# New SBUF places for the tiles that TensorE reads, in a graph attention kernel on eight cores

## The chip, the cores and the metric

One Trainium2 chip (trn2), all 8 NeuronCores. Each core works on its own 16 graphs; the cores exchange nothing. The metric is the device time of the slowest core in microseconds (us), as the median of several executions. The profile is of one execution, on its slowest core.

## The reference

The input `x` is (128 graphs, 128 nodes, 384 features), `adj` is (128, 128, 128) of zeros and ones. Two attention layers run one behind the other, then a residual sum and a norm without learned parameters:

```python
for l in range(2):
    m_left  = einsum('bsh,oh->bso', h, W_left[l])
    m_right = einsum('bsh,oh->bso', h, W_right[l])
    u_left  = einsum('bih,bjh->bij', h, m_left)  / sqrt(384)
    u_right = einsum('bih,bjh->bij', h, m_right) / sqrt(384)
    u = where(j >= i, u_left, u_right)        # the reference writes this with masks of adj
    p = exp(u) * adj
    attention = p / (p.sum(axis=2) + 1e-10)
    h_lin = einsum('bsh,oh->bso', h, W_lin[l]) + b_lin[l]
    h = relu(layer_norm(attention @ h_lin) * ln_a[l] + ln_b[l])
out = layernorm(x + h)
```

## The kernel before

**Units.** A core's 16 graphs are four quads of four graphs, so that one row of columns is 4 x 128 = 512. A layer of a quad is a unit; the eight units run in the order of `UNITS`: (layer 0, quad 0), (0, 1), (0, 2), (1, 0), (0, 3), (1, 1), (1, 2), (1, 3). They are called u0 to u7 here.

**Three passes.** Every operand of a product is kept as two fp32r tiles, a high part (`_hi`) and a rest (`_lo`). A product is three matmuls into one accumulation: high x high, high x low, low x high (`three_passes`, L440 to L442; `sides` of u0 has them at L476, L479 and L482). Each matmul has its own load of a stationary tile of 128 x 128 (an LDWEIGHTS; engine PEld in the profile), so 1176 matmuls come with 1176 loads.

**Four kinds of product in a unit**, each with the sum over 384 features in three chunks:

- `sides`: six groups of 9 matmuls. Stationary: a block of `ws_hi` or `ws_lo` (the left and right weights). Moving: `h_hi` or `h_lo`, 512 columns. In u7 the groups are halves: twelve groups of 9 with 256 columns.
- `linear`: per graph 9 matmuls. Stationary: `h`. Moving: `wl_hi` or `wl_lo`, 384 columns.
- `scores`: per graph 9 matmuls. Stationary: `h`. Moving: `g_hi` or `g_lo` (what `sides` gave, split again), 256 columns.
- `context`: per graph 3 matmuls (L535 to L537, in a few places L542 to L549). Stationary: `p_hi` or `p_lo` (the attention weights). Moving: `lin_hi` with two more columns (386), `lin_lo` (384), `lin_hi`.

**Order.** Each engine's order is written out by hand. TensorE takes for u0 to u6: the six groups of `sides`, with the `context` of the unit before in between; `linear` of graphs 0 and 1; `scores` of four graphs; `linear` of graphs 2 and 3. u7 has an order of its own. ScalarE makes the high parts (L642 `g_hi`, L652 `lin_hi`, L670 `p_hi`), VectorE the rests of `g` (L820) and `p` (L869), the masks and the norms, GpSimd the rests of `h` and of `lin` and the masks from `adj`. `scores` of a unit wait for `g_lo`; `context` waits for `p_lo` and `lin_lo`.

**Places.** `sb(name, shape)` takes SBUF in the order of the calls, each tile behind the one before, rounded up to 32 bytes. The first tile, `ws_hi`, begins at byte 16512 of each partition (128 modulo 512). The starts of all blocks that one matmul reads lie whole multiples of 512 bytes apart inside `ws`, `wl`, `h`, `p`, `g` and `lin_lo`: 128 fp32 columns are 512 bytes, 384 are 1536. In `lin_hi` a graph's row has 386 columns, 1544 bytes, so graph b lies 8b bytes further modulo 512.

Adding up the sizes gives these starts modulo 512 before the change: `ws` 128, `wl` 128, `h` 192, `p` 256, `g` 384, `lin_lo` 256, `lin_hi` 192 + 8b (even units) or 224 + 8b (odd units).

Of the kernel before, what the change touches and what calls it, by code (L numbers as in the profile page):

```python
# [25 lines left out]
P = 128  # L26
QB = 4


def gnn_attention_resnorm_kernel(nc, x_nat, x0_t, x_t, adj_pair, w0_blocks, w1_side, w_lin_t, rows, cols, out):  # L30
    fp32, fp32r, bf16, i32 = mybir.dt.float32, mybir.dt.float32r, mybir.dt.bfloat16, mybir.dt.int32
    ALU, ACT = mybir.AluOpType, mybir.ActivationFunctionType

    B, S, H = x_nat.shape
    L = w_lin_t.shape[0]
    NQ = B // QB
    HC = H // P
    QS = QB * S
    NG = 2 * HC
    RING = 4  # L40
    BW = 32
    NB = P // BW
    HX = H + 2
    NM = 3
    WARM_UP, WARM_BETWEEN = 10, 3
    assert S == P and L == 2 and B % QB == 0 and NQ >= 4 and H % P == 0 and QS == 512

    INV_TEMPER = float(1.0 / np.float32(np.sqrt(H)))
# [16 lines left out]
    def quad(u):  # L65
        return UNITS[u][1]

    def is_unit(u, l=None):
        return 0 <= u < NU and (l is None or layer(u) == l)
# [21 lines left out]
    def path_count(u, b, gpsimd):  # L91

        return sum(by_gpsimd(v, c) == gpsimd for v in range(u + 1) if layer(v) == 1 for c in range(QB) if (v, c) <= (u, b))
# [43 lines left out]
    def soft_part_of(u, b):  # L137
        return next(i for i, bs in enumerate(soft_parts(u)) if b in bs)

    ctx = ExitStack()  # L140
    with ctx:
        def sb(name, shape, dt=fp32):
            return ctx.enter_context(nc.sbuf_tensor(name, shape, dt))
# [2 lines left out]
            return ctx.enter_context(nc.semaphore(name))  # L146


        ws_hi = sb("ws_hi", [P, L, 2, HC, H], fp32r)
        ws_lo = sb("ws_lo", [P, L, 2, HC, H], fp32r)  # L150
        wl_hi = sb("wl_hi", [P, L, HC, H], fp32r)
        wl_lo = sb("wl_lo", [P, L, HC, H], fp32r)


        row_tab = sb("row_tab", [P, 4, H])
        b_lin = [row_tab[:, 0, :], row_tab[:, 1, :]]
        a_row, b_row = row_tab[:, 2, :], row_tab[:, 3, :]
        col_tab = sb("col_tab", [P, 2, HC])
        use_right = sb("use_right", [P, QB, S], i32)
        exponents = sb("exponents", [P, 2, QB])  # L160
        warm = sb("warm", [P, 512], bf16)


        bias_hi, bias_lo = sb("bias_hi", [P, H], fp32r), sb("bias_lo", [P, H], fp32r)
        row_mean = sb("row_mean", [P, S], fp32r)


        def pair(name, shape, dt=fp32):
            return [sb(f"{name}{n}", shape, dt) for n in range(2)]

        h32 = pair("h32_", [P, HC, QS])
        h_hi, h_lo = pair("h_hi", [P, HC, QS], fp32r), pair("h_lo", [P, HC, QS], fp32r)
        lin_hi, lin_lo = pair("lin_hi", [P, QB, HX], fp32r), pair("lin_lo", [P, QB, H], fp32r)
        p_hi, p_lo = pair("p_hi", [P, QB, S], fp32r), pair("p_lo", [P, QB, S], fp32r)
        y = pair("y", [P, QB, HX])
        stat, mv = pair("stat", [P, QB, 6]), pair("mv", [P, QB, 2])
        sd, eps_s, den, k_ln = (pair(n, [P, QB]) for n in ("sd", "eps_s", "den", "k_ln"))
# [1 line left out]
        stat_o, mv_o = pair("stat_o", [P, QB, 9]), pair("mv_o", [P, QB, 2])  # L179
        rstd_o, nb_o = (pair(n, [P, QB]) for n in ("rstd_o", "nb_o"))  # L180
        nb_ln = pair("nb_ln", [P, QB])


        g_hi = sb("g_hi", [P, HC, QB, 2 * S], fp32r)
        g_lo = sb("g_lo", [P, HC, QB, 2 * S], fp32r)
        lin32 = sb("lin32", [P, QB, H])
        masks = [sb(f"masks{n}", [P, 2, QS]) for n in range(NM)]
        adj_nat = sb("adj_nat", [P, QS])
        z_t = sb("z_t", [P, NB, HC, QB, BW])
        x_res = sb("x_res", [P, QB, H])  # L190

        ps_r = ctx.enter_context(nc.psum_tensor("ps_r", [P, RING, QB, S], fp32))
        ps_u = ctx.enter_context(nc.psum_tensor("ps_u", [P, QB, 2 * S], fp32))
# [24 lines left out]
        def ctx_bank(b):  # L218
            return ps_c[:, b % 2, :]
# [78 lines left out]
        def soft_count(u, i):  # L298

            return u + i + 1  # L300
# [42 lines left out]
        def _(sp):  # L343
# [10 lines left out]
            def load_x(u):  # L354
                if u >= 2:

                    sp.wait_ge(h_hi_done, HC * (u - 1))
                    wait_h_lo(sp, u - 2, HC - 1)
                sp.dma_start(h32[u % 2][:, :, :].rearrange("p c n -> p (c n)"), x_t[quad(u), :, :]).then_inc(xt_loaded[quad(u)], 16)

            def load_masks(q):
                if q >= 1:
                    sp.wait_ge(mask_done, q)
                if q >= NM:
                    sp.wait_ge(p_full_done, UNIT_OF[1, q - NM] + 1)
                sp.dma_start(masks[q % NM][:, 1, :], adj_pair[q, :, 1, :]).then_inc(adj_loaded, 16)
                sp.dma_start(adj_nat[:, :], adj_pair[q, :, 0, :]).then_inc(adj_loaded, 16)
# [13 lines left out]
            def move_blocks(u):  # L381

                v = UNIT_OF[1, quad(u)]
                sp.wait_ge(h_hi_done, HC * (v - 1))
                wait_h_lo(sp, v - 2, HC - 1)
                sp.wait_ge(turned, QB * (before(u, 0) + 1))
                for a in range(NB):
                    for f in range(NB):
                        sp.dma_start(h32_blocks(v)[BW * f:BW * (f + 1), a, :, :, :],
                                     z_t[BW * a:BW * (a + 1), f, :, :, :]).then_inc(z_moved, 16)  # L390
# [18 lines left out]
            for u in range(NU):  # L409
# [4 lines left out]
                if is_unit(u + 2, 0):  # L414
                    load_x(u + 2)
                if is_unit(u + 2, 0) and quad(u + 2) < NM:
                    load_masks(quad(u + 2))
                if is_unit(u - 1, 0):
                    move_blocks(u - 1)
                if is_unit(u + 1, 0) and quad(u + 1) >= NM:  # L420
                    load_masks(quad(u + 1))
# [16 lines left out]
        def _(pe):  # L438
# [82 lines left out]
            def context(u, b):  # L521

                s = u % 2
                if u == 0 and b == 0:
                    pe.wait_ge(pads_done, 1)
                part = soft_count(u, soft_part_of(u, b))
                if u == LAST and b >= 2:
                    pe.wait_ge(act_z_done, path_count(u, b - 2, True))
                elif QB * u + b >= 2:
                    pe.wait_ge(y_done, QB * u + b - 1)  # L530
                o, ps, lins = ctx_bank(b)[:, 0:HX], (p_hi[s][:, b, :], p_lo[s][:, b, :]), (lin_hi[s][:, b, :], lin_lo[s][:, b, :])
                if (u, b) != (LAST - 1, 0) and u < LAST:
                    pe.wait_ge(p_lo_done, part)
                    pe.wait_ge(lin_lo_done, QB * u + b + 1)
                    pe.matmul(o, ps[0], lins[0], start=True, stop=False)  # L535
                    pe.matmul(o[:, 0:H], ps[0], lins[1], start=False, stop=False)  # L536
                    pe.matmul(o, ps[1], lins[0], start=False, stop=True).then_inc(ctx_done, 1)  # L537
                else:

                    pe.wait_ge(p_hi_done, part)  # L540
                    pe.wait_ge(lin_hi_done, QB * u + b + 1)
                    pe.matmul(o, ps[0], lins[0], start=True, stop=False)  # L542
                    if u == LAST and b >= 2:
                        pe.wait_ge(lin_lo_last_done, b - 1)
                    else:
                        pe.wait_ge(lin_lo_done, QB * u + b + 1)
                    pe.matmul(o[:, 0:H], ps[0], lins[1], start=False, stop=False)
                    pe.wait_ge(p_lo_done, part)
                    pe.matmul(o, ps[1], lins[0], start=False, stop=True).then_inc(ctx_done, 1)  # L549
# [5 lines left out]
            for u in range(LAST):  # L555
                for k in groups(u):
                    sides(u, k)
                    for b in context_after(u - 1, k):
                        context(u - 1, b)
                linear(u, 0)  # L560
                linear(u, 1)
                for b in range(QB):
                    scores(u, b)
                linear(u, 2)
                linear(u, 3)
# [3 lines left out]
            sides(u, 0)  # L569
            sides(u, 1)  # L570
            context(v, 0)
            context(v, 1)
            sides(u, 2)
            context(v, 2)
# [221 lines left out]
        def _(dve):  # L796
# [198 lines left out]
            for n in range(2):  # L995
                nc.vector.memset(lin_hi[n][:, :, H:H + 1].bitcast(fp32), 1.0)
                last = nc.vector.memset(lin_hi[n][:, :, H + 1:HX].bitcast(fp32), 0.0)
            last.then_inc(pads_done, 1)
# [316 lines left out]
```

## Time and profile before

| what | value |
|---|---|
| median of three runs | 224.44 us (223.34 to 224.55) |
| time of the profiled execution | 224.55 us |
| its span, first to last instruction, core 0 | 222.5 us |
| spans of the other cores | 220.1 to 221.2 us |
| TensorE matmul busy | 209.9 us, 94% of the span |
| VectorE, ScalarE, GpSimd busy | 159.7, 112.3, 106.3 us |

The profiled execution's time is 2.05 us longer than its span. A matmul's duration in the profile holds its way through the array, so that the durations of two neighbours overlap; what a matmul costs in a full stream is the distance from its start to the start of the next. That distance is called its spacing here. The times of the views count from the first instruction.

### The profile page before, as it was taken

What the parts mean: (1) busy time and instruction counts of PE and PEld (TensorE: products, weight loads), DVE (VectorE), ACT (ScalarE), POOL (GpSimd) and SP (SyncE); (2) the same over time, 40 slices, a digit from 0 to 9 for tenths busy, and PEclk for the clock granted to TensorE, in tenths of its full rate; (3) what the DMA queues carried; (4) which work ended last, traced back from release to release, by engine and by line L of the source; (5) the groups of instructions that cost most, each with busy time, mean ns of one, the idle gap of its engine ahead of it and who ended that gap; (6) DMA issues with size and microseconds to landing.
All of it is one profiled execution on the core that took longest, in us unless ns stands there. A gap on an engine that the chain in (4) does not pass through costs nothing.

```text
span 222.5 us, 3333 instructions; the slowest of 8 cores (220.1 to 222.5 us)
## 1 busy us (share of the span) xinstructions
PE 209.9 (94%) x1176; PEld 186.6 (84%) x1176; DVE 159.7 (72%) x357; ACT 112.3 (50%) x208; POOL 106.3 (48%) x117
## 2 busy tenths in 40 slices
PE   7899999999999999999999999999999999999920
PEld 2488998899888998899888997899888998999910
DVE  0647686459652696559689974759679986999994
ACT  2546825450546615550468217881468327762761
POOL 2008455355181723254139681265039754397941
PEclk9999999999999999999999999999999999999985
DMA  5996950300135002250123000900121035120033
GB/s 162 263 314 204 249 202 0 97 0 1 42 79 165 4 0 62 65 159 0 44 75 121 1 0 3 283 0 0 42 76 28 0 74 213 49 95 0 0 141 141
DMA packets 11264, 19.22 MB, mean 86 GB/s; under 512 B 1776, under 2 KB 8816, under 8 KB 11248
## 3 DMA queue, kind: packets, MB, share of 16 engines
q1 hardware_dynamic: 10960, 18.62, 27.8%
q10 hardware_dynamic: 288, 0.39, 0.8%
q8 instruction: 9, 0.15, 0.3%
q14 instruction: 7, 0.06, 0.1%
HBM read 12.72 MB, written 3.15 MB: 71 GB/s over the span
## 4 chain that ended last, share of the span: by engine, by line
PE 77%; DVE 13%; issue 3%; ACT 2%; DMA 2%; POOLq 0%; POOL 0%; DVEq 0%; ACTq 0%
PE ps_r L442 17%; PE ps_r L440 17%; PE ps_r L441 17%; PE ps_u L440 4%; PE ps_u L442 4%; PE ps_u L441 4%; PE ps_c L535 2%; PE ps_r L476 2%; PE ps_c L537 2%; DMA z_t<-w_blocks 2%; PE ps_c L536 2%; PE ps_r L479 2%; PE ps_r L482 2%; DVE stat_o L967 2%; DVE y L959 1%
## 5 line engine op out<-in xcount | busy, mean ns | idle before, releaser
L820 DVE TENSOR_TENSOR g_lo<-ps_r,g_hi 128x512 fp32r<-128x512 f32 (+1 forms) x54 | 33.4, 627 | 34.9 <-ACT g_hi L642 34.7
L1165 POOL TENSOR_TENSOR lin_lo<-lin,lin_hi 128x384 fp32r<-128x384 f32 x30 | 29.6, 1001 | 52.1 <-ACT lin_hi L652 52.1
L442 PE MATMUL ps_r<-h_hi,ws_lo 128*128 128x512 f32 (+1 forms) x144 | 52.5, 364 | 0.0
L440 PE MATMUL ps_r<-h_hi,ws_hi 128*128 128x512 f32 (+1 forms) x144 | 52.4, 364 | 0.0
L441 PE MATMUL ps_r<-h_lo,ws_hi 128*128 128x512 f32 (+1 forms) x144 | 52.3, 363 | 0.0
L642 ACT ACTIVATE g_hi<-ps_r 128x512 fp32r<-128x512 f32 (+1 forms) x54 | 29.3, 548 | 27.6 <-PE ps_r L442 20.6
L1160 POOL TENSOR_TENSOR h_lo<-h,h_hi 128x512 fp32r<-128x512 f32 x21 | 28.8, 1384 | 21.0 <-ACT h_hi L611 21.0
L652 ACT ACTIVATE lin_hi<-lin 128x384 fp32r<-128x384 f32 x31 | 15.5, 524 | 35.6 <-DVE lin L831 35.6
L442 PE MATMUL ps_r<-wl_hi,h_lo 128*128 128x384 f32 x96 | 32.3, 336 | 0.0
L441 PE MATMUL ps_r<-wl_lo,h_hi 128*128 128x384 f32 x96 | 32.2, 336 | 0.0
L440 PE MATMUL ps_r<-wl_hi,h_hi 128*128 128x384 f32 x96 | 32.2, 336 | 0.0
L442 PEld LDWEIGHTS ps_r<-h_hi,ws_lo 128*128 128x128 f32 x144 | 27.0, 188 | 4.5
L441 PEld LDWEIGHTS ps_r<-h_lo,ws_hi 128*128 128x128 f32 x144 | 27.1, 188 | 3.6
L440 PEld LDWEIGHTS ps_r<-h_hi,ws_hi 128*128 128x128 f32 x144 | 27.0, 188 | 3.5
L440 PE MATMUL ps_u<-g_hi,h_hi 128*128 128x256 f32 x96 | 26.9, 280 | 0.0
L441 PE MATMUL ps_u<-g_lo,h_hi 128*128 128x256 f32 x96 | 26.6, 277 | 0.0
L442 PE MATMUL ps_u<-g_hi,h_lo 128*128 128x256 f32 x96 | 26.6, 277 | 0.0
L440 PEld LDWEIGHTS ps_u<-g_hi,h_hi 128*128 128x128 f32 x96 | 18.0, 188 | 0.4 <-DVE g_lo L820 0.4
L441 PEld LDWEIGHTS ps_r<-wl_lo,h_hi 128*128 128x128 f32 x96 | 18.0, 188 | 0.1
L440 PEld LDWEIGHTS ps_r<-wl_hi,h_hi 128*128 128x128 f32 x96 | 18.0, 188 | 0.1
L442 PEld LDWEIGHTS ps_u<-g_hi,h_lo 128*128 128x128 f32 x96 | 18.1, 188 | 0.0
L441 PEld LDWEIGHTS ps_u<-g_lo,h_hi 128*128 128x128 f32 x96 | 18.0, 188 | 0.0
(99 smaller groups left out, 378.3 us busy)
## 6 DMA issues: line engine op xcount, KB each, us to landing
h<-z_t SPq DMA_DIRECT2D x64, 48.0 KB, 1.9
h<-x_t SPq DMA_DIRECT2D x3, 768.0 KB, 7.5
x_res<-x_nat SPq DMA_DIRECT2D x3, 768.0 KB, 6.3
out<-y SPq DMA_DIRECT2D x2, 768.0 KB, 4.1
y<-w_lin_t SPq DMA_DIRECT2D x2, 576.0 KB, 6.9
masks<-adj_pair SPq DMA_DIRECT2D x4, 256.0 KB, 4.0
adj_nat<-adj_pair SPq DMA_DIRECT2D x4, 256.0 KB, 4.9
h<-x_t SPq DMA_DIRECT2D x3, 256.0 KB, 5.6
```

Source lines behind the costliest of these rows:

```text
L440: pe.matmul(out_ap, a_hi, b_hi, start=first, stop=False)
L441: pe.matmul(out_ap, a_hi, b_lo, start=False, stop=False)
L442: return pe.matmul(out_ap, a_lo, b_hi, start=False, stop=last)
L476: pe.matmul(o, a_hi, b_hi, start=c == 0, stop=False)
L479: pe.matmul(o, a_lo, b_hi, start=False, stop=False)
L482: last = pe.matmul(o, a_hi, b_lo, start=False, stop=c == HC - 1)
L535: pe.matmul(o, ps[0], lins[0], start=True, stop=False)
L642: nc.scalar.activation(g_hi[:, m, bs.start:bs.stop, side * S:(side + 1) * S], group_bank(u, k, bs), ACT.Copy).then_inc(g_hi_done, 1)
L652: nc.scalar.activation(lin_hi[u % 2][:, b, 0:H], lin_sum(u, b), ACT.Copy).then_inc(lin_hi_done, 1)
L820: nc.vector.tensor_tensor(g_lo[at], group_bank(u, k, bs), g_hi[at].bitcast(fp32), ALU.subtract).then_inc(g_lo_done, 1)
L1160: nc.gpsimd.tensor_tensor(split_chunk(h_lo, u, c), h32_chunk(u, c), split_chunk(h_hi, u, c).bitcast(fp32), ALU.subtract).then_inc(h_lo_don ...
L1165: nc.gpsimd.tensor_tensor(lin_lo[u % 2][:, b, :], lin32[:, b, :], lin_hi[u % 2][:, b, 0:H].bitcast(fp32), ALU.subtract).then_inc(lin_lo_do ...
```

## The change

Tiles are allocated in another order, with unused gaps between them, and a graph's row of `lin_hi` becomes 400 columns wide (1600 bytes) in place of 386. No instruction is added, dropped or put elsewhere, and no shape that an engine works on changes.

```diff
+    HS = 400
+    START = dict(ws=320, wl=192, h=0, p=0, g=192, lin_hi=192, lin_lo=192)
...
+        SBUF_BASE = 16512
+        used = [SBUF_BASE]
+
+        def spare(name, start):
+            gap = (start - used[0]) % 512
+            if gap:
+                sb(name, [P, gap // 4])
+            used[0] = start
+
+        spare("spare_ws", START["ws"])
         ws_hi = sb("ws_hi", [P, L, 2, HC, H], fp32r)
         ws_lo = sb("ws_lo", [P, L, 2, HC, H], fp32r)
+        spare("spare_wl", START["wl"])
         wl_hi = sb("wl_hi", [P, L, HC, H], fp32r)
         wl_lo = sb("wl_lo", [P, L, HC, H], fp32r)
+        spare("spare_h", START["h"])
         row_tab = sb("row_tab", [P, 4, H])
...
         h32 = pair("h32_", [P, HC, QS])
         h_hi, h_lo = pair("h_hi", [P, HC, QS], fp32r), pair("h_lo", [P, HC, QS], fp32r)
-        lin_hi, lin_lo = pair("lin_hi", [P, QB, HX], fp32r), pair("lin_lo", [P, QB, H], fp32r)
+        spare("spare_p", START["p"])
         p_hi, p_lo = pair("p_hi", [P, QB, S], fp32r), pair("p_lo", [P, QB, S], fp32r)
...
+        spare("spare_g", START["g"])
         g_hi = sb("g_hi", [P, HC, QB, 2 * S], fp32r)
         g_lo = sb("g_lo", [P, HC, QB, 2 * S], fp32r)
+        spare("spare_lin_lo", START["lin_lo"])
+        lin_lo = pair("lin_lo", [P, QB, H], fp32r)
+        spare("spare_lin_hi", START["lin_hi"])
+        lin_hi = pair("lin_hi", [P, QB, HS], fp32r)
...
-                o, ps, lins = ctx_bank(b)[:, 0:HX], (p_hi[s][:, b, :], p_lo[s][:, b, :]), (lin_hi[s][:, b, :], lin_lo[s][:, b, :])
+                o, ps, lins = ctx_bank(b)[:, 0:HX], (p_hi[s][:, b, :], p_lo[s][:, b, :]), (lin_hi[s][:, b, 0:HX], lin_lo[s][:, b, :])
```

The small tables, `y`, `warm`, the bias tiles and the statistics move behind `x_res`. The distance from the stationary tile's start to the moving tile's start, modulo 512, per kind of product:

| kind | before | after |
|---|---|---|
| `sides` | 64 | 192 |
| `linear` | 448 | 192 |
| `scores` | 192 | 192 |
| `context`, `lin_lo` | 0 | 192 |
| `context`, `lin_hi`, even units | 448 + 8b | 192 + 64b |
| `context`, `lin_hi`, odd units | 480 + 8b | 448 + 64b |

The last row after the change follows from 4 x 1600 bytes, which is 12.5 x 512.

## Rows read from the trace of the kernel before

**Rows 1.** The page: span; busy time, share and instructions of TensorE and VectorE.

```profile
span 222.5 us, 3333 instructions; the slowest of 8 cores (220.1 to 222.5 us)
PE 209.9 (94%) x1176; PEld 186.6 (84%) x1176; DVE 159.7 (72%) x357; ACT 112.3 (50%) x208; POOL 106.3 (48%) x117
```

**Rows 2.** The page: the chain that ended last, by engine.

```profile
PE 77%; DVE 13%; issue 3%; ACT 2%; DMA 2%; POOLq 0%; POOL 0%; DVEq 0%; ACTq 0%
```

**Rows 3.** Busy time by stretch: u1, u6, then the two parts of u7.

```profile
core 0: us, PE busy (x) PEld busy (x) DVE busy (x) ACT busy (x) POOL busy (x), PEclk, DMA share, GB/s
32.40:57.30 24.90, 24.90 (x140) 22.64 (x139) 16.33 (x33) 10.22 (x20) 11.01 (x11) 1.00 0.07 22
...
157.60:182.90 25.30, 25.30 (x140) 22.86 (x139) 21.74 (x45) 13.32 (x24) 14.48 (x14) 1.00 0.19 43
...
197.30:210.70 13.40, 13.32 (x99) 12.82 (x97) 12.65 (x41) 6.81 (x19) 11.78 (x14) 1.00 0.01 1
```

**Rows 4.** Timeline of TensorE in u3: start, duration. `scores`, then the first of `linear`.

```profile
100.30 0.28 PE L441 MATMUL ps_u<-g_lo,h_hi 128*128 128x256 f32 x1
...
103.82 0.28 PE L442 MATMUL ps_u<-g_hi,h_lo 128*128 128x256 f32 x1
103.93 0.33 PE L440 MATMUL ps_r<-wl_hi,h_hi 128*128 128x384 f32 x1
```

**Rows 5.** The same, u7: one run of 18 `sides` with 256 columns.

```profile
197.27 0.28 PE L440 MATMUL ps_r<-h_hi,ws_hi 128*128 128x256 f32 x1
...
199.39 0.34 PE L542 MATMUL ps_c<-lin_hi,p_hi 128*128 128x386 f32 x1
```

**Rows 6.** The same, 18 of `linear` later than rows 4: the next `sides` matmul.

```profile
107.05 0.39 PE L440 MATMUL ps_r<-h_hi,ws_hi 128*128 128x512 f32 x1
```

**Rows 7.** The same, u4: one run of 27 `sides` with 512 columns.

```profile
115.37 0.39 PE L440 MATMUL ps_r<-h_hi,ws_hi 128*128 128x512 f32 x1
...
121.32 0.40 PE L442 MATMUL ps_r<-h_hi,ws_lo 128*128 128x512 f32 x1
121.56 0.34 PE L440 MATMUL ps_r<-wl_hi,h_hi 128*128 128x384 f32 x1
```

**Rows 8.** The same, u6: `scores` behind a wait, up to the next `linear`.

```profile
176.07 0.39 PE L440 MATMUL ps_u<-g_hi,h_hi 128*128 128x256 f32 x1
176.30 0.28 PE L441 MATMUL ps_u<-g_lo,h_hi 128*128 128x256 f32 x1
...
179.71 0.34 PE L440 MATMUL ps_r<-wl_hi,h_hi 128*128 128x384 f32 x1
```

**Rows 9.** Groups by shape: count, busy us, mean ns; idle time before.

```profile
L535 PE MATMUL ps_c<-lin_hi,p_hi 128*128 128x386 f32 x27 | 9.3, 346 | 0.4 <-issue 0.2 <-ACT y L682 0.2
...
L536 PE MATMUL ps_c<-lin_lo,p_hi 128*128 128x384 f32 x27 | 9.1, 336 | 0.0
```

**Rows 10.** Timeline of VectorE in u4, with idle time before.

```profile
118.26 0.69 DVE L820 TENSOR_TENSOR g_lo<-ps_r,g_hi 128x512 fp32r<-128x512 f32 x1 [0.48 <-ACT g_hi L642]
...
124.85 0.68 DVE L820 TENSOR_TENSOR g_lo<-ps_r,g_hi 128x512 fp32r<-128x512 f32 x1
```

**Rows 11.** Timeline of TensorE: its waits in u4 and at u5's first `context`.

```profile
125.28 0.28 PE L442 MATMUL ps_u<-g_hi,h_lo 128*128 128x256 f32 x1
125.58 0.38 PE L440 MATMUL ps_u<-g_hi,h_hi 128*128 128x256 f32 x1
...
136.12 0.40 PE L442 MATMUL ps_r<-h_hi,ws_lo 128*128 128x512 f32 x1
136.74 0.41 PE L535 MATMUL ps_c<-lin_hi,p_hi 128*128 128x386 f32 x1 [0.23 <-issue]
```

**Rows 12.** The chain that ended last, in order of time, from 168 us.

```profile
168.14 0.61 ACT g_hi L642
...
187.75 0.41 PE ps_c L535
...
197.47 0.45 DVE lin L831
```

More of the change, by code:

```diff
@@ L157, in gnn_attention_resnorm_kernel @@
         a_row, b_row = row_tab[:, 2, :], row_tab[:, 3, :]
[L158 to L165, printed above, removed]
         def pair(name, shape, dt=fp32):
@@ L172, in gnn_attention_resnorm_kernel @@
         h_hi, h_lo = pair("h_hi", [P, HC, QS], fp32r), pair("h_lo", [P, HC, QS], fp32r)
-        lin_hi, lin_lo = pair("lin_hi", [P, QB, HX], fp32r), pair("lin_lo", [P, QB, H], fp32r)
+        spare("spare_p", START["p"])
         p_hi, p_lo = pair("p_hi", [P, QB, S], fp32r), pair("p_lo", [P, QB, S], fp32r)
+        spare("spare_g", START["g"])
+        g_hi = sb("g_hi", [P, HC, QB, 2 * S], fp32r)
+        g_lo = sb("g_lo", [P, HC, QB, 2 * S], fp32r)
+        spare("spare_lin_lo", START["lin_lo"])
+        lin_lo = pair("lin_lo", [P, QB, H], fp32r)
+        spare("spare_lin_hi", START["lin_hi"])
+        lin_hi = pair("lin_hi", [P, QB, HS], fp32r)
+        lin32 = sb("lin32", [P, QB, H])
+        masks = [sb(f"masks{n}", [P, 2, QS]) for n in range(NM)]
+        adj_nat = sb("adj_nat", [P, QS])
+        z_t = sb("z_t", [P, NB, HC, QB, BW])
+        x_res = sb("x_res", [P, QB, H])
+        use_right = sb("use_right", [P, QB, S], i32)
+        warm = sb("warm", [P, 512], bf16)
+        bias_hi, bias_lo = sb("bias_hi", [P, H], fp32r), sb("bias_lo", [P, H], fp32r)
+        row_mean = sb("row_mean", [P, S], fp32r)
         y = pair("y", [P, QB, HX])
@@ L181, in gnn_attention_resnorm_kernel @@
         nb_ln = pair("nb_ln", [P, QB])
[L184 to L190, printed above, removed]
+        col_tab = sb("col_tab", [P, 2, HC])
+        exponents = sb("exponents", [P, 2, QB])
         ps_r = ctx.enter_context(nc.psum_tensor("ps_r", [P, RING, QB, S], fp32))
```

## The prediction

> **What bounds the kernel now.** I read the page first. TensorE's matmuls cover 94% of the span [rows 1] and the chain that ended last runs through TensorE for 77% of it, through VectorE for 13% [rows 2]. By stretch [rows 3], TensorE is busy for all 24.90 us of u1 while VectorE works 16.33; in u6 VectorE has 21.74 of 25.30, and in the late part of u7 12.65 of 13.40. So the matmul stream is the bound in most units, and VectorE shares the bound in some. The granted clock is 1.00 in all three stretches: the upper of the two levels, 2.4 GHz.
>
> The second reading is the spacing of matmuls, in streams where nothing waits. `scores` of u3 (32 from 100.30 to 103.93) take 113.4 ns each for 256 columns [rows 4]. `sides` of u7 have 256 columns too: 18 from 197.27 to 199.39, 117.8 ns each [rows 5]. `linear`, 384 columns: 18 from 103.93 to 107.05, 173.3 ns [rows 4, 6]. `sides` of u4, 512 columns: 26 from 115.37 to 121.32, 228.8 ns [rows 7]. One column a cycle at 2.4 GHz is 106.7, 160.0 and 213.3 ns, so each matmul carries an excess: 6.7 ns in `scores`, 11.1 in the `sides` of 256 columns, 13.3 in `linear`, 15.5 in the `sides` of 512. The reader is to see that rows 4 and rows 5 hold the same shape and differ by 4.4 ns; and that `scores` is the one kind whose moving tile already lies 192 bytes past its stationary one. The load of the next stationary tile runs beside the current moving tile, and within a kind both keep their places modulo 512, so a clash of the two reads by place is a reading that fits.
>
> **The change, part by part.** *Spare tiles and the new order* issue nothing. *Operands of VectorE, ScalarE and GpSimd* move with them; shapes and row pitches stay, except that ScalarE's writes and GpSimd's and VectorE's reads of `lin_hi` go at a pitch of 1600 bytes. I cost these at nothing: each such instruction touches one run of 384 columns, and GpSimd and ScalarE are busy for less than half of u1 [rows 3], so some ns more in them lie beside TensorE. In the late part of u7 there is no such cover; 1% of VectorE's 12.65 us there would be 0.13 us either way. No DMA and no wait is added or moved.
>
> *`scores`* keep the distance of 192: nothing.
>
> *`sides`, `linear`, and the `lin_lo` matmul of `context`* go from 64, 448 and 0 to 192. The trace has 192 at 256 columns alone, so what it gives at 384 and 512 is bounded by two readings of the rows. Reading A: the excess at 192 is the 6.7 ns of `scores` whatever the columns. That saves 4.4 ns at 256, 6.6 at 384, 8.8 at 512. Reading B: the clash is a fixed 4.4 ns a matmul, and the rest of the excess grows with the columns for another reason: 4.4 at all three. Neither is nearer, so I take the middle, 4.4, 5.5 and 6.6 ns.
>
> *What of this is on the path.* A faster matmul counts only where TensorE sets the pace. In u4 VectorE runs without a gap from 118.26, where it takes up `g_lo` after waiting 0.48 us, to the `g_lo` at 124.85 [rows 10] for which TensorE's start at 125.58 waited; the next wait, at 136.74, is again for VectorE's work [rows 11]. The matmuls from 118.3 to 136.7 therefore buy longer waits and no time. The chain leaves TensorE at 168.14 in the same way, comes back at 187.75 and goes to VectorE for good at 197.47 [rows 12]. What is late next in these stretches is VectorE's chain of norms, mask and `p_lo`.
>
> Left are 11 to 118.3, 136.7 to 168 and 187.75 to 197.47. By the program's order these hold: `sides` of 512, u0 to u3 48 + 3 x 54 = 210 (u0's first six are cold or waiting), u4 9 + 9 + 9 + 13 = 40, u5 36, u6 36: 322. `linear`: 4 x 36 in u0 to u3, 36 in u5, 18 in u7: 198. `sides` of 256 in u7: 27. `lin_lo` of `context`: 26. Sum: 322 x 6.6 = 2.13 us, 198 x 5.5 = 1.09, 27 x 4.4 = 0.12, 26 x 5.5 = 0.14; together 3.5 us. By reading B it is 573 x 4.4 = 2.5 us; by reading A 2.83 + 1.31 + 0.12 + 0.17 = 4.4 us.
>
> *`lin_hi` of `context`* gets distances of 192 + 64b and 448 + 64b, so that of eight cases only one has 192. Its first matmul now lasts 346 ns against 336 for `lin_lo` [rows 9], with some waits in it. Two such matmuls for each of the 26: 52 x 10 ns bounds this by 0.5 us either way; I take nothing, as the new places are spread over all distances like the old ones.
>
> **Forecast.** Against the profiled execution's 224.55 us (0.1 us over the median of the runs, 224.44): 224.55 - 3.5 = 221.0 us, with 220.1 to 222.0 by readings A and B.
>
> **Rivals.**
>
> *1. The place is not what makes the difference.* For it: in u6 the same `scores`, at the same places, run behind the wait at 176.07 with 29 from 176.30 to 179.71, 117.6 ns each [rows 8], just as the `sides` of 256 columns do. So 192 does not ensure the short spacing, and something in how the stream was entered decides as well. Against it: `scores` of u3 run short throughout, and no stretch of `sides` that I read does. If the distance does nothing, the time stays at 224.4 us. The Trainium skill, page "TensorE: Matmul & The Clock Gate", section "What happens when you issue a matmul", speaks for this rival: TensorE has two independent SBUF read ports, and loading the next weights takes no read bandwidth from the running matmul, so that no distance could matter. By that rule the trace agrees in rows 8 and disagrees in rows 4 against rows 5. Chance 0.17.
>
> *2. Slower: 192 suits 256 columns and harms the longer tiles.* With 512 columns the moving tile reads on long after the load, and the place where the two meet may fall worse. The nearest price: the last `sides` matmul before `linear`, whose next stationary tile is `h`, at distance 0, takes 121.56 - 121.32 = 240 ns [rows 7], 11 over its neighbours. It decides once the longer kinds' spacing rises at all; if the 322 `sides` and 198 `linear` on the path each took 7 ns more, two thirds of that price, it is 520 x 7 = 3.6 us: 228.2 us. Against it: nothing in the trace has 192 slower than another distance. Chance 0.11.
>
> *3. More than `scores` show.* If the excess of 6.7 ns in `scores` belongs to the load, which at 256 columns has only 113 ns for itself, the longer kinds could lose more. The end is no excess at all: 322 x 15.5 + 198 x 13.3 + 27 x 11.1 + 26 x 13.3 = 8.3 us, 216.3 us. Half way between reading A and that end is 6.3 us, 218.2 us. Against it: `scores` themselves keep 6.7. Chance 0.10. The same page, section "Back-to-back issue gap", gives N / 2.4 + 2.5 ns for a matmul of N columns by itself; the estimate from it would be 573 x 2.5 = 1.4 us above that end, 217.7 us, which no row here shows for this type.
>
> **How the numbers follow.** The forecast has 0.62. The range takes it, rival 1 and half of rival 3: 218.5 to 224.7 us. Half of rival 3 (0.05) and rival 2 (0.11) stay outside. About 0.5% (1.1 us) is what a measurement of this kernel can tell from no change. Faster: the forecast and rival 3, 0.72. Same: rival 1, 0.17. Slower: rival 2, 0.11. A forecast that comes true by half, with some streams entered as in rows 8, gives 222.8 us and is still faster.
>
> **What would show it.** Right: spacing of `sides` at 512 near 222 ns in place of 228.8, of `linear` near 168 in place of 173.3, of `sides` at 256 near 113.4; `scores` unchanged; the waits of rows 11 longer by some tenths of a us; u1 near 24.5 us in place of 24.9. Reading A or B shows by 220 or 224.4 ns at 512. Rival 1 shows as spacings unchanged, rival 2 as `sides` over 229 ns, rival 3 as `sides` below 220. The prediction is wrong in its path if the spacings fall and the span does not, with TensorE's waits grown in u1 to u3; it is wrong in its side costs if instructions of VectorE or ScalarE on the moved tiles last longer.

## The result and the profile after

The median of four runs is 226.92 us (226.81 to 227.11), against 224.31 us (223.34 to 224.55) for four runs of the kernel before: a ratio of 1.0114, with a 95% interval of 1.0085 to 1.0143. The change makes the kernel slower by 2.6 us. The profiled execution took 227.11 us with a span of 225.0 us, on core 5. In some executions several cores ran at a lower granted clock (0.86 on cores 4 to 7 in `sides_at_0`): ratios leave these out, and are not given where hardly any others are left, and spacings are read from cores at the full clock.

The page of the kernel after: span, busy times, the chain by engine, and one group of GpSimd.

```profile
span 225.0 us, 3333 instructions; the slowest of 8 cores (222.6 to 225.0 us)
PE 212.1 (94%) x1176; PEld 187.2 (83%) x1176; DVE 159.7 (71%) x357; ACT 112.0 (50%) x208; POOL 108.6 (48%) x117
...
PE 77%; DVE 13%; issue 3%; ACT 2%; DMA 2%; POOLq 0%; POOL 0%; DVEq 0%; ACTq 0%
...
L1179 POOL TENSOR_TENSOR lin_lo<-lin,lin_hi 128x384 fp32r<-128x384 f32 x30 | 31.8, 1073 | 50.4 <-ACT lin_hi L666 50.4
```

The chain has the shares of before [rows 2]; TensorE is busy 2.2 us longer than in [rows 1]. No other engine stands in its way: the one side cost is GpSimd's, whose `lin_lo` reads `lin_hi` at the pitch of 1600 bytes and lasts 1073 ns in place of 1001, off the path (GpSimd has 0% of the chain).

Busy time by stretch after: u1, u6, and the late part of u7. Columns as in [rows 3].

```profile
32.95:58.26 25.31, 25.31 (x139) 22.85 (x139) 15.99 (x34) 9.96 (x19) 11.30 (x11) 1.00 0.07 22
160.05:185.32 25.27, 25.27 (x139) 22.66 (x139) 21.56 (x45) 13.12 (x24) 14.60 (x14) 1.00 0.19 41
199.78:213.41 13.63, 13.49 (x100) 12.83 (x99) 12.85 (x41) 6.79 (x19) 12.02 (x14) 1.00 0.00 1
```

u1 lasts 25.31 us in place of 24.90, TensorE busy throughout, at the same granted clock of 1.00 (2.4 GHz). u6 lasts 25.27, as before on that core; on five of the eight cores it took about 25.15 before. So the loss lies mostly in some units. The spacings say why. Timeline of TensorE after: start, duration, engine, line, operation.

```profile
101.50 0.28 PE L454 MATMUL ps_u<-g_hi,h_hi 128*128 128x256 f32 x1
...
105.74 0.34 PE L454 MATMUL ps_r<-wl_hi,h_hi 128*128 128x384 f32 x1
...
108.92 0.40 PE L454 MATMUL ps_r<-h_hi,ws_hi 128*128 128x512 f32 x1
...
117.34 0.39 PE L454 MATMUL ps_r<-h_hi,ws_hi 128*128 128x512 f32 x1
...
123.64 0.34 PE L454 MATMUL ps_r<-wl_hi,h_hi 128*128 128x384 f32 x1
...
126.75 0.28 PE L454 MATMUL ps_u<-g_hi,h_hi 128*128 128x256 f32 x1
...
127.32 0.28 PE L456 MATMUL ps_u<-g_hi,h_lo 128*128 128x256 f32 x1
127.54 0.39 PE L454 MATMUL ps_u<-g_hi,h_hi 128*128 128x256 f32 x1
...
138.15 0.39 PE L456 MATMUL ps_r<-h_hi,ws_lo 128*128 128x512 f32 x1
138.85 0.42 PE L549 MATMUL ps_c<-lin_hi,p_hi 128*128 128x386 f32 x1 [0.31 <-issue]
...
199.78 0.28 PE L454 MATMUL ps_r<-h_hi,ws_hi 128*128 128x256 f32 x1
...
201.84 0.34 PE L556 MATMUL ps_c<-lin_hi,p_hi 128*128 128x386 f32 x1
```

Four things are to be seen.

1. `sides` with 512 columns got slower: 27 of them from 117.34 to 123.64 take 6.30 us, 233.3 ns each, against 6.19 us for the 27 of [rows 7], 229.3 each.
2. `scores` of u3 got slower, though their distance is unchanged: 36 from 101.50 to 105.74 are 117.8 ns each, against 113.4 in [rows 4]. The trace shows the same in u1, u2, u3 and u5 on all eight cores, and 113.3 in u4 and u6 where nothing waits. In u0 four cores have the long spacing, and one core had it before.
3. `linear` behind them takes 18 matmuls from 105.74 to 108.92, 176.7 ns each, against 173.3 [rows 4, 6]; in u4, from 123.64 to 126.75, it still takes 172.8.
4. `sides` with 256 columns (u7) got faster, as forecast: 18 from 199.78 to 201.84 are 114.4 ns each, against 117.8 in [rows 5].

The waits that the prediction left off the path are there: TensorE starts at 127.54 and at 138.85 behind VectorE's work, as in [rows 11]. In u4 the slower `sides` use up part of the first wait.

Unit by unit, from the start of the first `sides` (in u0 of the seventh, where the full stream begins) to the start of the next unit's, the two profiled executions differ by 0.25 us in u0, 1.36 in u1 to u3 together, 0.10 in u4, 0.52 in u5, -0.06 in u6 and 0.07 from u7 on. These sum to 2.24 us. On every core u1 to u3 take 74.6 us before and 76.0 after. The other 0.26 us of the 2.5 between the spans lies ahead of u0's full stream, where TensorE still waits for its first tiles; that stream begins between 8.7 and 10.9 us before and between 8.8 and 11.2 after, by core, so this part is no sign of the change. A unit such as u3 is made up like this: `sides` 0.20 us, `scores` 0.14, its two halves of `linear` 0.04 and 0.06.

### The profile page after: what moved, and what is told of

It is laid out like the page before. It is cut to its first block, busy times and chain, and to the rows that moved or that the text cites. A ratio compares the mean times of both kernels' runs of the same rounds, so it can differ in the third digit from the quotient of the medians.

```text
span 225.0 us, 3333 instructions; the slowest of 8 cores (222.6 to 225.0 us)
## 1 busy us (share of the span) xinstructions
PE 212.1 (94%) x1176; PEld 187.2 (83%) x1176; DVE 159.7 (71%) x357; ACT 112.0 (50%) x208; POOL 108.6 (48%) x117
## 4 chain that ended last, share of the span: by engine, by line
PE 77%; DVE 13%; issue 3%; ACT 2%; DMA 2%; POOLq 0%; POOL 0%; DVEq 0%; ACTq 0%
PE ps_r L456 17%; PE ps_r L454 17%; PE ps_r L455 17%; PE ps_u L454 4%; PE ps_u L456 4%; PE ps_u L455 4%; PE ps_c L549 2%; PE ps_r L490 2%; DMA z_t<-w_blocks 2%; PE ps_c L551 2%; PE ps_c L550 2%; PE ps_r L493 2%; PE ps_r L496 2%; DVE stat_o L981 2%; DVE y L973 2%
## 5 line engine op out<-in xcount | busy, mean ns | idle before, releaser
L1179 POOL TENSOR_TENSOR lin_lo<-lin,lin_hi 128x384 fp32r<-128x384 f32 x30 | 31.8, 1073 | 50.4 <-ACT lin_hi L666 50.4
```

What stands on the lines that cost most here:

```text
L1179: nc.gpsimd.tensor_tensor(lin_lo[u % 2][:, b, :], lin32[:, b, :], lin_hi[u % 2][:, b, 0:H].bitcast(fp32), ALU.subtract).then_inc(lin_lo_do ...
```

## The experiments

Places are the values of `START` (bytes modulo 512) and the pitch `HS` of `lin_hi`. "Distance" is from the stationary tile's start to the moving tile's. Three kinds of cause stood against each other: the distance of each kind of product, the absolute place or order of the tiles, and a condition that a stream inherits from what ran just ahead of it. All kernels that compute the result are made from the changed one, with its order of allocation; "the old places" below are those of `old_places`, the first run. Ratios are against the kernel before on the same chip; its medians there were 224.4 to 224.7 us. Where a spacing of `sides` is called a mean, it is taken from start to start inside the runs of 9 to 27 matmuls; by that measure the kernel before has 229.3 ns and the changed one 233.3.

### Is it the new order, or the absolute place?

`old_places`: the changed kernel's order of allocation, with the old distances.

```diff
-    HS = 400
+    HS = 386
-    START = dict(ws=320, wl=192, h=0, p=0, g=192, lin_hi=192, lin_lo=192)
+    START = dict(ws=128, wl=128, h=192, p=256, g=384, lin_hi=192, lin_lo=256)
```

> The changed kernel's new order of tiles, with all starts modulo 512 and the pitch of lin_hi as before the change. Theories A and B: spacings as before (229, 173 to 175, 113.4 ns) and 224.4 us. Theory D: 226.9 us.

Measured: 224.75 us, ratio 1.0005 [0.9978, 1.0032]; from u1 on every kind of product has its old spacing. The order, the spare tiles and the small tables' new home cost nothing that shows.

`shifted`: the old distances, with every tile 192 bytes lower.

```diff
+    START = dict(ws=448, wl=448, h=0, p=64, g=192, lin_hi=0, lin_lo=64)
```

> All distances as before the change, every tile that TensorE reads shifted by the same 192 bytes down, so that h starts at 0 as in the changed kernel. Theories A and B: nothing changes, 224.5 us, sides 229 ns, scores 113.3. Theory C (absolute place): scores at 117.7 ns in several units, 225 us or more.

Measured: 224.65 us, ratio 1.0014 [0.9989, 1.0039]; old spacings from u1 on. (In u0 five cores have the long `scores`, against one in the kernel before and in `old_places`.) A common shift of all places does not matter. What the change lost, it lost by relative places.

### The distance by itself

`sweep`: streams of 24 equal matmuls, each with its load, begun with TensorE idle; 16 distances in steps of 32 bytes, at 256, 384 and 512 columns.

> This kernel leaves out the whole computation: it copies x to the output and meanwhile runs streams of 24 equal matmuls (fp32r, stationary 128x128, moving 256, 384 or 512 columns), each from an idle engine, at 16 distances from stationary to moving tile in steps of 32 bytes; a second moving tile 256 bytes further repeats every second distance. Theory A (the cost depends on distance and length together): at 256 columns distance 192 near 113.4 ns and 64 near 117.8; at 512 columns distance 64 near 229 and 192 near 233; at 384 columns 192 and 448 both 173 to 177; the second moving tile the same as the first at equal distance. Theory B (only how a stream was entered decides, not the distance): one spacing for each length at all distances, as every stream is entered alike. Theory C (the absolute place matters, not the distance): the second moving tile gives another pattern by distance than the first.

Timeline of TensorE in `sweep`, core 0: start and duration of each stream. The stationary tiles `st_a`, `st_c`, `st_g`, `st_k`, `st_o` lie 0, 64, 192, 320 and 448 bytes ahead of `mov_zero`.

```profile
23.15 3.10 PE L102 MATMUL ps<-mov_zero,st_c 128*128 128x256 f32 x24 [0.20 <-DVE ping L97]
...
36.40 3.01 PE L102 MATMUL ps<-mov_zero,st_g 128*128 128x256 f32 x24 [0.20 <-DVE ping L97]
...
49.52 3.09 PE L102 MATMUL ps<-mov_zero,st_k 128*128 128x256 f32 x24 [0.20 <-DVE ping L97]
...
62.77 3.01 PE L102 MATMUL ps<-mov_zero,st_o 128*128 128x256 f32 x24 [0.20 <-DVE ping L97]
...
143.76 5.75 PE L102 MATMUL ps<-mov_zero,st_a 128*128 128x512 f32 x24 [0.20 <-DVE ping L97]
...
155.77 5.78 PE L102 MATMUL ps<-mov_zero,st_c 128*128 128x512 f32 x24 [0.20 <-DVE ping L97]
...
179.94 5.86 PE L102 MATMUL ps<-mov_zero,st_g 128*128 128x512 f32 x24 [0.20 <-DVE ping L97]
```

Two streams of one length differ by 23 spacings, of which the first few are still irregular: 0.08 to 0.09 us at 256 columns is some 4 ns a matmul. At 256 columns, 192 is shorter than 64; at 512 columns it is longer, and 0 is the shortest. Distances 64 and 320, and 192 and 448, give the same: what counts is the distance modulo 256. Spacings from start to start in the steady part of each stream, in ns, over all cores, by distance modulo 256:

| columns | 0 | 32 | 64 | 96 | 128 | 160 | 192 | 224 |
|---|---|---|---|---|---|---|---|---|
| 256 | 120.0 | 116.7 to 117.8 | 117.8 | 120.0 | 118.7 | 117.3 or 118.7 | 113.3 (once 117.8) | 118.3 |
| 384 | 173.3 | 173.3 | 173.3 | 176.7 | 175.5 to 176.0 | 173.3 | 173.3 to 176.7 | 173.3 |
| 512 | 226.7 | 233.3 | 228.9 | 233.3 | 232.4 | 234.3 | 233.3 | 233.3 |

Read for the change: `sides` went from 228.9 to 233.3, `linear` from 448 to 192, which is no change, and `sides` of 256 columns from 117.8 to 113.3.

`entry`: the same streams, begun behind a leading matmul of 128 to 512 columns in place of an idle engine.

> This kernel leaves out the whole computation too: streams of 24 equal matmuls at two distances for each length (256: 192 and 64; 384: 192 and 448; 512: 192 and 64), each behind one leading matmul of 128 to 512 columns at distance 0, or none. Theory A: the spacing of the later matmuls is the same whatever led. Theory B: at a fixed distance and length two or more spacings occur, 113.4 and 117.8 ns at 256 columns, 173.3 and 176.7 at 384, chosen by the length of the leader, and each lasts to the end of the stream.

Timeline of TensorE in `entry`, core 0: a leader, then 24 matmuls at distance 192; leaders of 384 and 448 columns.

```profile
46.49 0.44 PE L102 MATMUL ps<-mov_zero,st_a 128*128 128x384 f32 x1 [0.20 <-DVE ping L94]
46.77 2.99 PE L99 MATMUL ps<-mov_zero,st_g 128*128 128x256 f32 x24
...
53.43 0.47 PE L102 MATMUL ps<-mov_zero,st_a 128*128 128x448 f32 x1 [0.20 <-DVE ping L94]
53.74 2.90 PE L99 MATMUL ps<-mov_zero,st_g 128*128 128x256 f32 x24
```

The same 24 matmuls take 2.99 or 2.90 us, in their steady part 117.8 or 113.3 ns each, by what ran one matmul ahead, and a stream that has settled keeps its spacing to its end. Which leader gives which differs from core to core. At 384 columns and distance 192 or 448 it is 173.3, 174.7 or 176.7; at 512 columns and 192 always 233.3; at 512 and 64 it is 228.9 in 98 of 104 streams and 233.3 in six; at 256 and 64 always 117.8. So 192 has two conditions at 256 and 384 columns, as [rows 8] hinted.

`entry_more`: the same for other distances, and the streams of `sweep` with the moving tile 64 bytes further.

> This kernel leaves out the whole computation: streams as in the entry run, at 512 columns distance 0, 384 columns distances 0, 64 and 224, 256 columns distance 32; then, from a moving tile 64 bytes further, distances 0, 64, 128 and 192 at each length. Theory A: one spacing for each pair, as the sweep gave it (226.7; 173.3; 116.7). Theory B: two or more for some pair. Theory C: the moving tile at 64 gives other spacings than the sweep at equal distances; else 120.0, 117.8, 119.0, 113.3 at 256 columns and 226.7, 228.9, 232, 233.3 at 512.

Measured: 512 columns at distance 0 always 226.7 to 227.4, 384 columns at 0, 64 and 224 always 173.3, whatever led; with the moving tile at another place the spacings of the table for each distance, but for one of eight streams at 256 columns and 64 (113.3) and one at 128 (120.0). The idea that the moving tile's own place decides fell here; some distances have one condition only.

### One part at a time, in the kernel

`sides_alone`: the old places with `sides` alone at 192.

```diff
-    START = dict(ws=128, wl=128, h=192, p=256, g=384, lin_hi=192, lin_lo=256)
+    START = dict(ws=0, wl=128, h=192, p=256, g=384, lin_hi=192, lin_lo=256)
```

> All places as before the change, but the weights of sides moved so that sides alone have the distance 192. Theory A (own distance and length): sides of 512 columns 233.3 ns in place of 229, linear and scores as before: 322 x 4.4 ns = 1.4 us on the path, 226.1 us. Theory B (sides also set how linear and scores are entered): besides, scores go to 117.7 and linear to 176.5 ns in u1, u2, u3 and u5, 36 x 4.4 + 36 x 2.5 ns = 0.25 us in each, 227.1 us. If linear or context is the one that sets the entry, scores stay at 113.3.

Measured: ratio 1.0041 [0.9996, 1.0086], 0.9 us, which by the time alone is not quite clear of no change. The spacings are: `sides` 233.2 ns in the mean, `scores` 113.3 in u0 to u3 and u5 on every core. The 512 columns alone carry part of the loss, and leave `scores` there as they were.

`sides_at_64`: the changed kernel with `sides` put back.

```diff
-    START = dict(ws=320, wl=192, h=0, p=0, g=192, lin_hi=192, lin_lo=192)
+    START = dict(ws=448, wl=192, h=0, p=0, g=192, lin_hi=192, lin_lo=192)
```

> The changed kernel with the weights of sides alone moved, so that sides have the distance 64 again as before, and linear, scores and context keep 192. Theory A: sides of 512 columns go from 233.3 back to 229 ns (378 of them x 4.4 = 1.7 us less), those of 256 columns from 113.4 to 117.8 (108 x 4.4 = 0.5 us more, much of it beside VectorE's work); scores and linear stay as in the changed kernel; time near 225.7 us. Theory B: what sides do also sets how linear and scores are entered, so that scores return to 113.4 ns and linear to 173.3 in u1 to u3 and u5 as well; time near 224.4 us. Theory D (the new order of the tiles or the 400-column pitch costs the time): 226.9 us, as the changed kernel.

Timeline of TensorE in `sides_at_64`: 18 `sides` of u3, then its `scores`.

```profile
92.63 0.40 PE L454 MATMUL ps_r<-h_hi,ws_hi 128*128 128x512 f32 x1
...
96.77 0.34 PE L549 MATMUL ps_c<-lin_hi,p_hi 128*128 128x386 f32 x1
...
100.45 0.28 PE L454 MATMUL ps_u<-g_hi,h_hi 128*128 128x256 f32 x1
...
104.69 0.34 PE L454 MATMUL ps_r<-wl_hi,h_hi 128*128 128x384 f32 x1
```

`sides` are back, 4.14 us for 18, 230 ns each; `scores` still take 4.24 us for 36, 117.8 ns each. The time is 225.51 us, ratio 1.0031 [1.0001, 1.0061]. So there are two losses, and undoing the one leaves the other. (In time this is just clear of no change; the spacings are plain.)

`linear_alone` (`wl` to 384: distance 192), `context_alone` (`lin_hi` and `lin_lo` to 448, `HS` 400: distances of 192 as in the change) and `linear_context` (both), each on the old places:

```diff
+    START = dict(ws=128, wl=384, h=192, p=256, g=384, lin_hi=192, lin_lo=256)   # linear_alone
+    START = dict(ws=128, wl=128, h=192, p=256, g=384, lin_hi=448, lin_lo=448)   # context_alone
+    START = dict(ws=128, wl=384, h=192, p=256, g=384, lin_hi=448, lin_lo=448)   # linear_context
```

> All places as before the change, but linear alone has the distance 192 in place of 448. By the sweep these two are the same distance modulo 256, so theory A and B both give no change in what linear costs in a given state. Theory A: 224.7 us, the scores at 113.3 ns. If the place of linear sets the entry (theory B, entry by linear): scores at 117.7 ns in u1 to u3 and u5, 4 x 36 x 4.4 ns = 0.6 us or more, 225.3 us.

> All places as before the change, but context alone as in the change: lin_lo at distance 192, lin_hi at a pitch of 1600 bytes. Theory A: only context's own matmuls change, 0.2 us at most either way, 224.7 us, the scores at 113.3 ns. If context sets the entry of linear and scores in u1 to u3 and u5, where it comes right before linear (theory B, entry by context): scores at 117.7 and linear at 176.5 ns there, 225.7 us.

> All places as before the change, but linear and context both as in the change, sides and scores left. Each of the two by itself left the scores at 113.3 ns in u1 to u3. If the pair sets the entry (theory B, entry by what runs before scores): scores at 117.7 ns in most of u1 to u5, as with sides at 64 in the changed kernel, and the time like that run's, near 225.4 us. If the absolute start of the tiles matters (theory C), which the changed kernel shifts by 192 bytes for h: scores stay at 113.3 ns and the time at 224.7 us.

Measured: `linear_alone` has the spacings of before from u1 on (profiled execution 224.60 us); 448 and 192 are one distance modulo 256. `context_alone`: `scores` 113.3 from u1 to u3 and in u5, `sides` 229.7 in the mean against 229.3, profiled execution 225.28 us. `linear_context`: 224.72 us, ratio 1.0020 [0.9989, 1.0050], `scores` 113.3 in u1 to u3 and u5 on every core. The last is the telling one: it has the same four distances within its kinds as `sides_at_64`, and yet its `scores` are short. Timeline of TensorE in `linear_context`, core 2, `scores` of u3 and the next `linear`:

```profile
98.06 0.28 PE L454 MATMUL ps_u<-g_hi,h_hi 128*128 128x256 f32 x1
...
102.16 0.33 PE L454 MATMUL ps_r<-wl_hi,h_hi 128*128 128x384 f32 x1
```

That is 4.10 us for 36, 113.9 ns each, against 4.24 above. What differs is how the tiles of one kind lie against those of the next: in `linear_context` `p`, `lin_lo` and `lin_hi` lie 64 bytes further past `h` than in the changed kernel, where `p` begins level with `h` modulo 512. In the kernel before, `p` lies 64 bytes past `h` too. `linear_context` also has the pitch of 1600 bytes: that pitch costs no time that shows.

`sides_at_0`: the old places with `ws=192`, `sides` at distance 0.

> All places as before the change, but sides have the distance 0, which the sweep shows as the shortest at 512 columns (226.7 ns) and the longest at 256 (120.0). Theory A: 322 x 2.2 ns = 0.7 us less on the path, in u7 27 x 2.2 ns = 0.06 us more: 224.0 us, below the kernel before. Theory B: the same, if scores stay at 113.3 ns; up to 1 us more, 225.0 us, if sides at 0 send linear and scores into the longer spacing.

Measured on cores 0 to 3: `sides` 228.7 ns in the mean, `sides` of 256 columns about 119, spans of 220.3 to 223.0 us, about like before.

### The condition that scores and linear inherit

`changed_context_64_higher`: the changed kernel with the tiles of `context` (`p`, `lin_hi`, `lin_lo`) 64 bytes higher. All distances within the kinds stay those of the change.

```diff
-    START = dict(ws=320, wl=192, h=0, p=0, g=192, lin_hi=192, lin_lo=192)
+    START = dict(ws=320, wl=192, h=0, p=64, g=192, lin_hi=256, lin_lo=256)
```

> The changed kernel with the tiles of context 64 bytes higher, so that p begins 64 past h again; every kind keeps the distance of the change. Theory E: scores back to 113.3 and linear to 174 ns in u1, u2, u3 and u5, sides stay at 233.3: 1.0 us less than the changed kernel, 225.9 us. Theory A: 226.9 us as the changed kernel, scores at 117.7 ns there.

Timeline of TensorE: `scores` of u3, the next `linear`, the next `sides`.

```profile
100.72 0.28 PE L454 MATMUL ps_u<-g_hi,h_hi 128*128 128x256 f32 x1
...
104.82 0.33 PE L454 MATMUL ps_r<-wl_hi,h_hi 128*128 128x384 f32 x1
...
107.94 0.39 PE L454 MATMUL ps_r<-h_hi,ws_hi 128*128 128x512 f32 x1
...
112.13 0.34 PE L549 MATMUL ps_c<-lin_hi,p_hi 128*128 128x386 f32 x1
```

`scores` are back at 113.9 ns and `linear` at 173.3, while 18 `sides` still take 4.19 us, 232.8 ns each. The time is 225.99 us, ratio 1.0071 [1.0050, 1.0093], 0.9 us under the changed kernel. So in the changed kernel the longer `scores` come from where `context` lies against the other tiles, not from their own places.

`context_64_lower`: the reverse on the old places, `p` level with `h`.

```diff
-    START = dict(ws=128, wl=128, h=192, p=256, g=384, lin_hi=192, lin_lo=256)
+    START = dict(ws=128, wl=128, h=192, p=192, g=384, lin_hi=128, lin_lo=192)
```

> All places as before the change, but the three tiles of context (p, lin_lo, lin_hi) all 64 bytes lower modulo 512: every kind keeps its own distance, and p begins level with h in place of 64 past it. Theory E (the crossing from sides to context and from context to linear sets the spacing that linear and scores then take): scores at 117.7 ns and linear longer in u1, u2, u3 and u5, 0.16 to 0.25 us in each, 225.4 us. Theory A (own distances alone): no change, 224.7 us, scores 113.3 ns.

Measured: 224.90 us, ratio 1.0018 [0.9996, 1.0040]. `scores` went to 117.7 on all cores in u2 only, and part of `linear` to 176.4. The cure holds, its reverse only in part: with the old distances `p` level with `h` is not enough.

`chains`: a unit's order without gaps and without `context`: 18 like `sides` at distance 0 or 64, 18 like `linear` at each of 16 distances, 36 like `scores` at 192, 18 like `linear`, all twice.

> This kernel leaves out the whole computation: chains of 18 matmuls like sides (distance 0 or 64), 18 like linear at one of 16 distances, 36 like scores at 192, 18 like linear again, with no gap inside a chain, each chain twice. Theory E': scores take 113.3 or 117.7 ns by what ran just before them, the same in both repeats and on most cores, and each length of linear keeps its own; with linear at 64 behind sides at 0 scores at 117.7 as in sides_0_linear_64, and some other distance gives sides 226.7, linear 173.3 and scores 113.3. If which spacing the scores take is chance, repeats and cores differ at every distance.

Timeline of TensorE in `chains`, core 0, `sides` at distance 0: `linear` at distance 0 (`wl_a`), then at 64 (`wl_c`).

```profile
24.53 3.31 PE L107 MATMUL ps<-wl_a,h_all 128*128 128x384 f32 x18
27.68 4.24 PE L109 MATMUL ps<-g_all,h_all 128*128 128x256 f32 x36
...
54.42 3.28 PE L107 MATMUL ps<-wl_c,h_all 128*128 128x384 f32 x18
57.54 4.40 PE L109 MATMUL ps<-g_all,h_all 128*128 128x256 f32 x36
```

The same 36 `scores` take 4.24 or 4.40 us (113.3 or 117.8 ns from start to start) by where the `linear` tile ahead of them lies. Behind `sides` at 0 this is settled in all 16 cases (8 cores, twice): `linear` at 0, 32 and 128 leaves 113.3, at 64, 96, 160, 192 and 224 it leaves 117.8. Behind `sides` at 64 it reads otherwise: `linear` at 192, the pairing of the kernel before, leaves 113.3 in 16 of 16, at 64 in none, at 160 in 10. So the spacing of `scores` depends on `linear` ahead of them and on `sides` ahead of that. `sides` at 64 show a second condition of their own here: with `linear` at 192 or 448, 19 of 32 runs of them take 233.3 ns in place of 228.9.

### A better version?

`sides_0_linear_64` (old places with `ws=192`, `wl=256`), `sides_0_linear_0` (`ws=192`, `wl=192`) and `sides_0_linear_0_context_64_lower` (the same with `p=192, lin_hi=128, lin_lo=192`) put the long tiles at distances of the table with one condition only.

> All places as before the change, but sides at distance 0 (226.7 ns at 512 columns by the sweep) and linear at 64 (173.3 ns). Theory A: 322 x 2.2 ns + 198 x 0.8 ns = 0.9 us less on the path, u7's sides of 256 columns 27 x 2.2 ns = 0.06 us more: 223.6 us, faster than before by 0.4%. Theory B: the same less what the scores lose where they are entered in the longer spacing, at most 0.16 us a unit: up to 224.4 us.

> All places as before the change, but sides and linear both at distance 0, which in the chains gave 226.7, 173.3 and then scores at 113.3 ns on every core. Theory E holds in the kernel: scores at 113.3 ns in all units, linear 173.3, sides of 512 columns 227 ns; 322 x 1.5 to 2.2 ns and 198 x 0.8 ns less, 27 x 2 ns more: 0.6 to 0.8 us less than before, 223.8 us. If context in between upsets it, scores at 117.7 ns in u1 to u3 and u5 and 224.5 us or more.

> The same with the tiles of context 64 bytes lower, so that p begins level with h. Scores at 113.3 and linear at 173.3 ns again if linear at 0 takes the same spacing whatever the crossing was: 223.8 us. If the crossing decides: scores at 117.7 ns in some of u1 to u5, 224.5 us.

Measured: `sides_0_linear_64` 224.82 us, ratio 1.0017 [0.9988, 1.0046]: `sides` 228.3 in the mean and `linear` 173.2 to 173.4, but `scores` 117.7 in u0 to u3 and u5 on all cores, as `chains` shows for `linear` at 64. `sides_0_linear_0`: 224.50 us, ratio 0.9997 [0.9973, 1.0021]; with `context` lower 224.54, ratio 0.9992 [0.9969, 1.0014]. In both, `scores` are at 113.3 in u0 to u3 and u5 on all cores, as `chains` shows for `linear` at 0; the first two kernels differ in the place of `linear`'s tiles alone, so here that place decides what `scores` take. Timeline of TensorE in `sides_0_linear_0`: 27 `sides` of u6, then 18 `sides` of 256 columns in u7.

```profile
166.16 0.39 PE L454 MATMUL ps_r<-h_hi,ws_hi 128*128 128x512 f32 x1
...
172.31 0.33 PE L454 MATMUL ps_r<-wl_hi,h_hi 128*128 128x384 f32 x1
...
197.52 0.28 PE L454 MATMUL ps_r<-h_hi,ws_hi 128*128 128x256 f32 x1
...
199.67 0.34 PE L556 MATMUL ps_c<-lin_hi,p_hi 128*128 128x386 f32 x1
```

These 27 take 6.15 us against 6.19 in [rows 7]; runs behind `context` or `linear` begin with two to nine matmuls at 224 to 237 ns before they settle at 226.7, so that the mean is 228.9 against 229.3. From u1 on `linear` takes 173.4 to 174.8, no less than before, and `sides` of 256 columns take 119.4 in place of 117.8 and give some back. What is left, some tenths of a us at most, is under what these runs can tell: no version was shown to beat the kernel before.

## Why the prediction was wrong

*The bound and the path* held in the main. TensorE's stream sets the pace in u1 to u3 and u5, and VectorE's work ends the waits in u4 and at u5's first `context`. The sum over 322 `sides` was put on the right stretches; u4 differs by 0.10 us.

*The reading of the spacings* held for its own two rows: 113.4 against 117.8 at 256 columns is a matter of the distance, as `sweep` shows without the rest of the kernel, and the `sides` of 256 columns came down as forecast. Their term was 0.12 us; from the first `sides` behind the `context` of 187.75 [rows 12] to 197.27 [rows 5] the trace of before has 8.92 us, and the same stretch after, from 190.96 to 199.78, has 8.82: 0.10 us, of which 0.08 in its 27 `sides`.

*The step that failed* is the carry of that reading to longer tiles: "what it gives at 384 and 512 is bounded by two readings of the rows", 4.4 to 8.8 ns of gain at 512. The measured value is -4.4 ns: 233.3 for 228.9. Both readings took the excess to follow from 192 alone; the table shows that each length has its own best distance, 192 at 256 columns and 0 at 512. The term 322 x 6.6 = 2.13 us gained became 322 x 4.4 = 1.4 us lost by the steady spacings; in u1 to u3 it is about 0.20 us a unit, 3.8 ns each, since some runs of nine were already above 229 in the kernel before.

*The `linear` term*, 198 x 5.5 = 1.09 us, was never there: 448 and 192 are the same distance modulo 256, and `linear_alone` moves nothing. The forecast counted distances modulo 512 without a row that shows this period. The kernel before held 173.3 in `linear` at what is the same distance as the one that the forecast meant to bring.

*"`scores` keep the distance of 192: nothing"* failed too. They lost 4.4 ns each in four units, with `linear` beside them some 0.24 us a unit, 1.0 us in all. `changed_context_64_higher` gives these back by moving `context` alone, 0.9 us. [rows 8] had shown that the entry of a stream decides; rival 1 named it, but I priced it as a chance of no gain and not as a loss elsewhere.

*Rival 2* came true in its sign and for `sides`. Its price of 7 ns on 520 matmuls was too high for the `sides` (4.4) and wrong for `linear`, which lost 2 to 3.5 ns in four units, and by what runs ahead of it.

*Rival 1* says that the place is not what makes the difference. The runs refute this half: the same shape takes 113.3 to 120.0 ns at 256 columns by distance alone. Its other half, that the entry of a stream decides as well, is what `entry` and `chains` show. The Trainium skill, page "TensorE: Matmul & The Clock Gate", section "What happens when you issue a matmul", states that loading the next weights takes no read bandwidth from the running matmul. If no distance could matter by that rule, as the prediction took it, `sweep` would have one spacing for each length; this case's trace does not agree, and the measurement decides. That the two reads clash by place is how I explain the dependence on the distance; it is argued, not shown.

*The side costs* were nothing on the path, as forecast; they appeared on GpSimd (72 ns more for each `lin_lo` on the profiled cores), whose reads of `lin_hi` the prediction had named and put beside TensorE.

What stays open is the rule of the inherited condition: which event at the end of one kind of product sets what the next stream keeps. The changed kernel and its cure differ in where `context` lies against `h`; u4 and u6, where 27 `sides` stand between `context` and `linear`, keep the short spacing even in the changed kernel. `chains`, and `sides_0_linear_64` against `sides_0_linear_0`, show that the `linear` tile's place does it too. No single distance that I tried to read out of these runs fits them all.

## What to carry to other kernels

A spacing that a trace shows for one tile length says nothing about the same placing at another length: measure each length in streams of its own before moving tiles, and sweep the distance to find its period. Then run the streams in the kernel's own order, since the spacing of one can be set by the one ahead of it; a kind of product that the change does not touch has to be watched as well. Where the spacings of the candidates lie within some per cent of each other, a placing is a balance between the kinds, and a rule that fits one of them can lose on the others.

## What the runs showed of the hardware

- The spacing of fp32r matmuls, each with its own load, depends on the distance of moving and stationary tile modulo 256 bytes and on the length: 113.3 to 120.0 ns at 256 columns, 173.3 to 176.7 at 384, 226.7 to 234.3 at 512, all at the upper clock level (`sweep`). The absolute place made no difference (`shifted`, `entry_more`).
- A stream can have one of two spacings at the same places (113.3 or 117.8; 173.3 or 176.7), set by what ran ahead and, once settled, kept to its end (`entry`, `chains`); 512 columns at 192 and 384 at 0 and 64 showed one only.
- A pitch of 1600 in place of 1544 bytes for one operand made GpSimd's 384-column subtraction 1073 ns in place of 1001 on the profiled cores; over all cores its mean is 1058 to 1111 ns in the five kernels with 1600 bytes and 980 to 1034 in the ten with 1544.
